# One group of eight head pairs in the iterative inverse of a Nyström attention layer

**Profiler page.** One profiled execution on the slowest core, in us unless ns is written; L12 is line 12 of the kernel. 1 busy time (PEld: TensorE's weight loads), 2 busy tenths in 40 slices (PEclk: granted clock), 3 DMA queues, 4 the chain that ended last, 5 costly groups with the idle time before them and its releaser, 6 DMA issues. The chain is left out here.

```text
span 2461.0 us, 42889 instructions
## 1 busy us (share of the span) xinstructions
PE 2085.9 (85%) x16392; PEld 1897.9 (77%) x16392; DVE 1391.3 (57%) x3028; ACT 829.7 (34%) x1488; POOL 806.2 (33%) x599
## 2 busy tenths in 40 slices
PE   5888888883899999995998999989865999999940
PEld 4777777873899999995776876866754999999940
DVE  4888888882444444434566666666562444444433
ACT  1222222220544444442332332323122444444420
POOL 2333444444333333324121321411214222222246
PEclk8888988885999999998898998999886999999975
DMA  7000000001333333313000110100003333333224
GB/s 303 1 1 1 18 13 18 17 13 60 129 116 116 115 115 115 115 58 110 14 23 1 38 34 1 53 10 5 32 3 110 118 120 119 116 115 115 87 82 145
DMA packets 86504, 170.81 MB, mean 69 GB/s; under 512 B 13536, under 2 KB 60128, under 8 KB 85344
## 3 DMA queue, kind: packets, MB, share of 16 engines
q1 hardware_dynamic: 74080, 135.44, 16.1%
q0 software_dynamic: 12288, 33.57, 4.0%
HBM read 116.55 MB, written 52.43 MB: 69 GB/s over the span
## 5 line engine op out<-in xcount | busy, mean ns | idle before, releaser
L372 PEld LDWEIGHTS psum<-a_vaug,a_sc 128*128 128x128 f32 x1024 | 142.5, 208 | 87.8 <-DVE a_sc L501 81.9
L372 PE MATMUL psum<-a_vaug,a_sc 128*128 128x17 f32 x1024 | 139.3, 270 | 74.3 <-DVE a_sc L501 74.3
L956 PE MATMUL psum<-g_e_w_high,g_e_hT_high 128*128 128x256 f32 x640 | 184.3, 288 | 6.4 <-DVE g_e_hT_low L1025 3.5
L956 PE MATMUL psum<-f_e_w_high,f_e_hT_high 128*128 128x256 f32 x640 | 184.3, 288 | 6.4 <-DVE f_e_hT_low L1025 3.5
L1025 DVE TENSOR_TENSOR g_e_hT_low<-g_e_h,g_e_hT_high 128x640 fp32r<-128x640 f32 x128 | 124.9, 991 | 112.2 <-ACT g_e_hT_high L992 110.1
L1025 DVE TENSOR_TENSOR f_e_hT_low<-f_e_h,f_e_hT_high 128x640 fp32r<-128x640 f32 x128 | 125.0, 991 | 111.3 <-ACT f_e_hT_high L992 109.0
L957 PE MATMUL psum<-f_e_w_low,f_e_hT_high 128*128 128x256 f32 x640 | 181.0, 283 | 0.0
L957 PE MATMUL psum<-g_e_w_low,g_e_hT_high 128*128 128x256 f32 x640 | 181.0, 283 | 0.0
L958 PE MATMUL psum<-g_e_w_high,g_e_hT_low 128*128 128x256 f32 x640 | 181.0, 283 | 0.0
L958 PE MATMUL psum<-f_e_w_high,f_e_hT_low 128*128 128x256 f32 x640 | 181.0, 283 | 0.0
L265 POOL TENSOR_TENSOR a_qbd_high<-a_phi_high,const 128x1024 fp32r<-128x1024 f32 x64 | 135.4, 2135 | 119.3 <-ACT a_phi_high L319 119.3
(11 more groups left out here) (270 smaller groups left out, 5821.4 us busy)
## 6 DMA issues: line engine op xcount, KB each, us to landing
expert_w<-in_w SPq DMA_DIRECT2D x64, 1024.0 KB, 5.8
slots_dram<-a_zero SPq DMA_DIRECT2D x1, 10240.0 KB, 35.3
f_e_tok<-slots_dram SPq DMA_DIRECT2D x16, 640.0 KB, 7.9
expert_out<-f_e_y SPq DMA_DIRECT2D x16, 640.0 KB, 7.3
g_e_tok<-slots_dram SPq DMA_DIRECT2D x16, 640.0 KB, 8.1
expert_out<-g_e_y SPq DMA_DIRECT2D x16, 640.0 KB, 7.4
x_tokens<-in_x SPq DMA_DIRECT2D x4, 1024.0 KB, 10.3
out<-x_tokens SPq DMA_DIRECT2D x8, 512.0 KB, 3.4
```

The costliest lines, as they stand in the source:

```text
L372: ins = pe.matmul(b_o[:, 17 * h:17 * h + 17], sc[:, h, :], vaug[:, q, h, :], start=False, stop=(h == NH - 1), skip_group_check=True)
L956: pe.matmul(out, high, w2_high[:, c, :], start=(c == 0), stop=False)
```

**Old kernel.**

| | us |
|---|---|
| median of three runs | 2451.99 (2445.28 to 2456.99) |
| the profiled execution, its own time | 2462.81 |
| the span of its profile | 2461.0 |

**Task.**

```python
def _moore_penrose_pinv(x, num_iters):          # num_iters = 6
    I = jnp.eye(m, dtype=x.dtype)
    V = x
    for _ in range(num_iters):
        KV = x @ V
        V = 0.25 * V @ (13.0 * I - KV @ (15.0 * I - KV @ (7.0 * I - KV)))
    return V
...
    attn2_inv = _moore_penrose_pinv(attn2, PINV_ITERS)
    out = attn1 @ (attn2_inv @ (attn3 @ v))
```

**Change tried.** All eight pairs become one group: the products of a step go to one bank of 512 columns (bank 0) in place of 256 columns in each of two, and those of ScalarE's step to banks 1 and 2, 320 columns in each, read by one instruction. There is one semaphore per kind in place of two, one eviction per step in place of two, and TensorE issues the matmuls of all eight pairs before it signals.

```diff
                 pairs(b, PR + 1)
                 for slot in range(3 * ITERS + 1):
 
-                    for group in range(2):
-                        inverse(b, (slot + 2) // 3 - 1, (slot + 2) % 3, group)
+                    inverse(b, (slot + 2) // 3 - 1, (slot + 2) % 3)
                     if more:
                         stages(slot + 3, project, b + 1)
                 for step in range(BT):
...
                             at_least(act, S["b3_psum"], PR * b + max(step - 2, 0))
                             act.activation(e3T[:, u, 0:4, :], bank[4][:, :].rearrange("p (a s) -> p a s", a=4), ACT.Copy).then_inc(S["e3Ta_ready"], 1)
 
-                def inverse(b, n, what, group):
+                def inverse(b, n, what):
                     if what != 2:
                         return
-                    g4 = slice(4 * group, 4 * group + 4)
                     scale = 1.0 if n < 0 else 0.25
-                    y = bank[1 + 2 * group][:, 0:320].rearrange("p (a c) -> p a c", a=4)
-                    act.wait_ge(S["y%s_psum" % "ab"[group]], y_count(b, n))
+                    y = psum[:, 1:3, 0:320].rearrange("p g (a c) -> p g a c", a=4)
+                    act.wait_ge(S["inv_y_psum"], y_count(b, n))
                     if n == ITERS - 1:
 
                         at_least(act, S["o_psum"], BT * b)
-                        act.activation(z_blk[TOP, g4, 0:16], y[TOP, :, 64:80], ACT.Copy, scale=scale)
-                        act.activation(z_blk[LOW, g4, 17:33], y[LOW, :, 64:80], ACT.Copy, scale=scale).then_inc(S["y%s_read" % "ab"[group]], 1)
+                        z4 = z_blk[:, :, :].rearrange("p (g a) c -> p g a c", g=2)
+                        act.activation(z4[TOP, :, :, 0:16], y[TOP, :, :, 64:80], ACT.Copy, scale=scale)
+                        act.activation(z4[LOW, :, :, 17:33], y[LOW, :, :, 64:80], ACT.Copy, scale=scale).then_inc(S["inv_y_read"], 1)
                         return
 
-                    act.wait_ge(S["x%s_psum" % "ab"[group]], x_count(b, n, 2))
-                    act.activation(pw[:, g4, :], y[:, :, :], ACT.Copy, scale=scale).then_inc(S["y%s_read" % "ab"[group]], 1)
+                    act.wait_ge(S["inv_x_psum"], x_count(b, n, 2))
+                    act.activation(pw[:, :, :].rearrange("p (g a) c -> p g a c", g=2), y, ACT.Copy, scale=scale).then_inc(S["inv_y_read"], 1)
 
                 def rows(b, step):
                     def exponentials(half):
...
                                 ins = pe.transpose(bank[4 + c][:, P * (s % 4):P * (s % 4) + P], e3[:, u, P * s:P * s + P], ident)
                             ins.then_inc(S["e3T_psum"], 1)
 
-                def inverse(b, n, what, group):
-                    ab = "ab"[group]
-                    xb, yb = bank[2 * group], bank[1 + 2 * group]
-                    xs, ys = S["x%s_psum" % ab], S["y%s_psum" % ab]
-                    g4 = range(4 * group, 4 * group + 4)
+                def inverse(b, n, what):
+                    xb, yb = bank[0], [bank[1], bank[2]]
+                    xs, ys = S["inv_x_psum"], S["inv_y_psum"]
                     if n < 0:
                         pe.wait_ge(S["kT_ready"], b + 1)
                         pe.wait_ge(S["w_ready"], b + 1)
                     else:
 
-                        pe.wait_ge(S["x%s_read" % ab], x_count(b, n, what - 1) if what else x_count(b, n - 1, 2))
+                        pe.wait_ge(S["inv_x_read"], x_count(b, n, what - 1) if what else x_count(b, n - 1, 2))
                         if what == 0:
-                            pe.wait_ge(S["y%s_read" % ab], y_count(b, n - 1))
+                            pe.wait_ge(S["inv_y_read"], y_count(b, n - 1))
                     if what < 2:
-                        for pr in g4:
+                        for pr in range(PR):
                             for rows64 in (TOP, LOW):
-                                ins = pe.matmul(xb[rows64, 64 * (pr % 4):64 * (pr % 4) + 64], pw[rows64, pr, 0:64],
+                                ins = pe.matmul(xb[rows64, 64 * pr:64 * pr + 64], pw[rows64, pr, 0:64],
                                                 (q1, q2)[what][rows64, pr, :], start=True, stop=True)
                         ins.then_inc(xs, 1)
                         return
                     lo = 0 if n < ITERS - 1 else 64
-                    for pr in g4:
+                    for pr in range(PR):
                         for rows64 in (TOP, LOW):
-                            ins = pe.matmul(yb[rows64, 80 * (pr % 4) + lo:80 * (pr % 4) + 80], q3[rows64, pr, :],
+                            ins = pe.matmul(yb[pr // 4][rows64, 80 * (pr % 4) + lo:80 * (pr % 4) + 80], q3[rows64, pr, :],
                                             pw[rows64, pr, lo:80], start=True, stop=True)
                     ins.then_inc(ys, 1)
                     if n < ITERS - 1:
-                        for pr in g4:
+                        for pr in range(PR):
                             for rows64 in (TOP, LOW):
-                                ins = pe.matmul(xb[rows64, 64 * (pr % 4):64 * (pr % 4) + 64], pw[rows64, pr, 0:64],
+                                ins = pe.matmul(xb[rows64, 64 * pr:64 * pr + 64], pw[rows64, pr, 0:64],
                                                 q3[rows64, pr, :], start=True, stop=True)
                         ins.then_inc(xs, 1)
...
                         rec2 = max2[:, :].unsqueeze(2).to_broadcast([P, PR, 64])
                         dve.tensor_tensor(pw[:, :, 0:64], s2[:, :, :], rec2, ALU.mult).then_inc(S["k_ready"], 1)
 
-                def inverse(b, n, what, group):
-                    ab = "ab"[group]
-                    g4 = slice(4 * group, 4 * group + 4)
-                    xb = bank[2 * group][:, 0:256].rearrange("p (a c) -> p a c", a=4)
+                def inverse(b, n, what):
+                    xb = bank[0][:, :].rearrange("p (a c) -> p a c", a=PR)
                     if what == 2 and n == ITERS - 1:
                         return
-                    dve.wait_ge(S["x%s_psum" % ab], x_count(b, n, what))
-                    done = S["x%s_read" % ab]
+                    dve.wait_ge(S["inv_x_psum"], x_count(b, n, what))
+                    done = S["inv_x_read"]
                     if what == 2:
-                        dve.scalar_tensor_tensor(q1[:, g4, :], xb, -1.0 if n < 0 else -0.25, eye[0], ALU.mult, ALU.add).then_inc(done, 1)
+                        dve.scalar_tensor_tensor(q1[:, :, :], xb, -1.0 if n < 0 else -0.25, eye[0], ALU.mult, ALU.add).then_inc(done, 1)
                     elif what == 0:
-                        dve.scalar_tensor_tensor(q2[:, g4, :], xb, -1.0, eye[1], ALU.mult, ALU.add).then_inc(done, 1)
+                        dve.scalar_tensor_tensor(q2[:, :, :], xb, -1.0, eye[1], ALU.mult, ALU.add).then_inc(done, 1)
                     else:
-                        dve.scalar_tensor_tensor(q3[:, g4, :], xb, -1.0, eye[2], ALU.mult, ALU.add).then_inc(done, 1)
+                        dve.scalar_tensor_tensor(q3[:, :, :], xb, -1.0, eye[2], ALU.mult, ALU.add).then_inc(done, 1)
```

More of the change, by code:

```diff
@@ L1176, in nystrom_attention @@
                  "s3_psum s3_chain neg3_ready e3_ready e3T_psum e3Ta_ready e3Tb_ready b3_psum b3_chain w_ready "
-                 "xa_psum xb_psum xa_read xb_read ya_psum yb_psum ya_read yb_read "
+                 "inv_x_psum inv_x_read inv_y_psum inv_y_read "
                  "s1_psum s1_chain s1_shifted e1_ready e1T_psum e1Ta_ready e1Tb_ready o_psum o_chain o_ready oT_psum oT_ready "
@@ L1181, in nystrom_attention @@
         ident = cst[:, C_IDENT:C_IDENT + P]
-        eye = [cst[:, C_EYE7 + 64 * n:C_EYE7 + 64 * n + 64].unsqueeze(1).to_broadcast([P, 4, 64]) for n in range(3)]
+        eye = [cst[:, C_EYE7 + 64 * n:C_EYE7 + 64 * n + 64].unsqueeze(1).to_broadcast([P, PR, 64]) for n in range(3)]
         TOP, LOW = slice(0, 64), slice(64, P)
@@ L1298, in pairs @@
                         pool.tensor_copy(qT[:, :, :], q_next[:, :, :]).then_inc(S["q_moved"], 1)
-                def inverse(b, n, what, group):
+                def inverse(b, n, what):
                     tile, odd = divmod(3 * (n + 1) + what - 3, 2)
-                    if group == 1 and not odd and 0 <= tile < BT and b > 0:
+                    if not odd and 0 <= tile < BT and b > 0:
                         send(BT * (b - 1) + tile)
@@ L1543, in rows @@
                             pe.wait_ge(S["k_blk_ready"], b + 1)
-                            for ab in "ab":
-                                pe.wait_ge(S["y%s_read" % ab], Y_PER * (b + 1))
+                            pe.wait_ge(S["inv_y_read"], Y_PER * (b + 1))
                         for half in range(2):
```

**Forecast.** TensorE was taken to bound the first three batches, and waits for evictions the last batch under the change. 15 us there plus 3 us in the first three made 18 us more; forecast 2469 us, between 2457 and 2488.

**After the run.** The kernel now needs 1.4% more time.

| | before | with the change |
|---|---|---|
| median, us (lowest to highest) | 2454.49 (2445.28 to 2458.65) | 2488.13 (2475.88 to 2494.47) |
| the profiled execution, its own time | 2462.81 | 2475.88 |
| its span | 2461.0 | 2474.1 |

The ratio is 1.0136, with a 95% interval of 1.0086 to 1.0186: the kernel is slower.

The account below looks back on a forecast made before the run.

Parts of the forecast that it names:

- Three waits of 0.95 to 1.05 us join each iteration of the last batch, which makes 7.1 us.: Last batch's inverse: with one group each step waits for the previous eviction, 4.2 + 2.9 = 7.1 us, not 4.61.
- The 4.2 us of matmuls: Last batch's inverse: pure issue time of one iteration's 128 matmul records on TensorE, some 4.2 us.
- Six times 2.5 is 15 us.: Last batch's inverse: six iterations, each 2.5 us longer through waits for evictions, add 15 us.
- The first three batches pay about 3 us.: Filled inverses: later-ending evictions fall under the next batch's projections, estimated at 1 us a batch, 3 us in all.
- The clock: one chance in five, and then 25 us.: Last batch's inverse: TensorE busy only 0.6 of the time may drop to the lower clock, another 25 us; one in five.
- The strongest way to the other side: fewer evictions on VectorE release TensorE sooner where there are projections between the steps.: Filled batches: TensorE released half a microsecond sooner in some 54 slots, 27 us back, about 2440 us; faster had chance 0.04.

**Why the prediction was right in direction and cause, and too low in size.**

The forecast was 2469 us, between 2457 and 2488, and so 17 us over the 2451.99 us before (its own sum, 18 us, gives 2470). Measured were 2488.13 us, at the upper end of that range and 33.6 us over the kernel before beside it, and a second time 2487.93 against 2456.71, a ratio of 1.0117 (1.0090 to 1.0143). The main cause is the last batch's inverse: each step of the inverse needs the eviction of the step before, and without the next batch's projections between its steps and without a second group to alternate with, TensorE idles through every eviction. An iteration of it takes 7.09 us in place of 4.61, and more where TensorE's clock falls between the idle stretches. With two groups put back in that batch alone, the kernel took 2461.90 us, 1.0011 (0.9994 to 1.0028) of the time before; with one group in that batch alone, 2475.80 us, 1.0076 (1.0054 to 1.0098).

**Three waits of 0.95 to 1.05 us join each iteration of the last batch, which makes 7.1 us.** Right: idle stretches of 1.11, 0.92 and 0.93 us, and 7.09 us. VectorE's 512 columns took 692 ns and ScalarE's 640 took 704, where 690 and 700 were reckoned. The 4.2 us of matmuls were right as well, 4.17 us of weight loads, though the row that they were taken from, 16 loads in 0.54 us, gives 4.3 for 128.

**Six times 2.5 is 15 us.** Nearly: between the first and the last eviction there are five full iterations, 5 x 2.48 = 12.4 us, and the final, shorter one added 1.3 us (6.7 us from the last of these evictions to the output tiles at full clock, in place of 5.4). That makes 13.7. Over the whole inverse, from the last transpose ahead of it to the output tiles, it is 14.5: 50.7 us with the waits filled by added matmuls, which hold the clock up and end before the eviction does, against 36.2 before.

**The first three batches pay about 3 us.** About right, but in another place. Their iterations take 8.8 and 9.54 us before and after alike, because the next batch's projection lasts longer than the longer eviction. They pay at the two ends of each inverse, where there is little or no projection left to do: waits of 0.17 to 0.26 and 0.20 us before became 0.70 to 0.79 and 0.93, some 3.9 us in the three batches, and the three inverses took 174.4 us in place of 169.8. The timing with the change in these three alone gives 2.7 us, between -1.5 and 6.9, so it can't tell this cost from nothing.

**The clock: one chance in five, and then 25 us.** This is the term that was mis-sized, and most of the miss that the traces show is here. The clock was set as a thing that happens or does not, and left out of the likeliest sum. In all three traces with one group in the last batch and nothing in its waits it fell, each time for part of the inverse: to 0.83 and 0.83 over the five iterations, and to 0.73 in the third, against 0.97 before. Two or three of the five iterations took 9.4 to 10.6 us instead of 7.08, which is 4.9, 4.8 and 8.5 us in sum. Ten added matmuls in each wait, whose results nobody reads, held the clock at 1.00 in the one trace that was taken and brought the five iterations to 35.42 us, from 40.28 and 43.87; the kernel's median went from 2487.93 to 2480.19 us.

The Trainium skill has a rule for this on its page "TensorE: Matmul & The Clock Gate", in the section "Part 1: The HAM clock gate (the "warmup" mystery)": the default state is throttled, and activity releases the throttle. This case's traces agree as to the direction, 0.50 to 0.68 in iterations that followed on idle stretches and 1.00 with them filled; other iterations with the same idle stretches kept 0.96 to 0.99.

**The strongest way to the other side: fewer evictions on VectorE release TensorE sooner where there are projections between the steps.** It did not come. VectorE did have less to do (33.33 of 51 us in place of 34.93), but TensorE was no earlier for it: its own order of steps and projections sets the 8.8 and 9.54 us, and in one such step it came back to the inverse 0.42 us after the eviction was over.

What stays open: by its whole length the last inverse is 17.6 and 24.0 us longer in the two traces of the change (53.8 and 60.2 us against 36.2), and the ends of the first three inverses add some 4 us. That is 22 to 28 us, where the two timings of the change give 33 us (21 to 45) and 28.8 us (22 to 35) by their ratios: the few microseconds between lie inside the intervals and are not explained. In the second trace of the change, an execution of 2490.73 us, the difference of 27.9 us from the traced execution of before falls into 24.3 us from the last batch's softmaxes to its output tiles and 3.7 us in those tiles; what the first three inverses cost is offset there by the second batch's softmaxes, which took 48.5 us at a granted clock of 0.93 in place of 52.4 at 0.86. The 3.7 us can't be laid on the change: with two groups put back in the last batch the same tiles took longer still (113.8 us at 0.71, against 112.9 at 0.73 in this trace and 109.2 at 0.78 before). With the gaps filled the kernel is 20.9 us slower than before by the ratio (15.8 to 26.3), where the waits, 14.5 and about 4 us, make 18.5.

**What to carry to other kernels.**

Two groups that alternate were worth their doubled fixed costs where the engine had nothing else to put into the wait: look for the stage, or the first and last turn of a loop, in which the filler work runs short, and price the change there, not by the mean. Where filler lasted longer than the eviction, merging the groups cost nothing and gave nothing, since the evicting engine was not the limit. And when a change opens gaps between TensorE's matmuls, put a loss of clock into the likeliest sum, not only into the range.

**What the runs showed of the hardware.**

TensorE's clock fell in a stretch in which its weight loads never stood idle for longer than 1.11 us at a time: after two iterations at 0.99, busy for 9.10 of 14.17 us, the next was granted 0.67 on the mean, and 9.45 us went by in place of 7.09. The same instructions, started at another moment, lost 4.9 us in one execution and 8.5 in another, so this stretch with gaps had no fixed price; with 20 matmul records in each gap, whose results nobody reads, the clock stayed at 1.00 and the loss did not occur in the execution traced.
